# Seven gathered units fewer, 112 counted tiles more, and a gate on the gathers of a graph layer

## Chip, cores, metric

One core of one Trainium2 chip runs the kernel. The metric is device time in microseconds (us) of one execution, the median of the runs.

## What is computed

The reference is one graph layer with a residual and a layer norm, over 12500 nodes of 64 features and 400000 edges, which are sorted by `dst`:

```python
h  = x @ node_w.T                      # 12500 x 64
rf = edge_attr @ review_w.T            # 400000 x 64
m  = (h[src] + rf) * edge_weight
out = layernorm(x + segment_sum(m, dst, 12500))
```

The kernel takes both matrix products behind the sums: it sums weighted rows of `x` and of `edge_attr` by `dst`, and multiplies the sums by the weights at the end.

## The kernel before

The 400000 edges are 3125 tiles of 128. There are two ways to handle a tile, and both run side by side.

**Gathered tiles.** The first 1600 tiles form 100 *units* of 16 tiles (`UNITS`, `UT`). For each unit POOL (GpSimd) issues 16 indirect DMAs (line 512), each of which fetches 128 rows of `x` by `src` into one of four slots of the tile `rows` (`SLOTS`), while SyncE loads the unit's `edge_attr` rows beside them (line 432). TensorE then sums a unit with 32 small matmuls (`sum_unit`, line 1206) and one more that spreads its slots over 128 nodes (`multiply_unit`, line 1216). POOL begins a unit's gathers once the unit four before it has been summed (line 507, the semaphore `unit_summed`).

**Counted tiles.** The other 1525 tiles are not gathered. VectorE builds two one-hot matrices for a tile (`hot_key`, line 766, and `hot_lo`, line 767), TensorE multiplies them into a table of weights by source node and destination slot in PSUM (`count_ps`, line 1284, four matmuls of 344 columns), and ScalarE, or VectorE for tiles 3, 7 and 11 of a group, copies it into `counts` (lines 1088 and 777). Eighteen tiles (`GT`) form a *group*; there are 85 groups, the first with 13 tiles. At the end of a group `sum_x` multiplies `x` by the counts: 98 products of 126 columns, 196 matmul records (line 1311). It needs the whole group's counts, so it stands alone on TensorE at the end of the group. Each counted tile adds one to the semaphore `counted`.

**Steps.** A step is one group with the units that are summed in it. The list `STEPS` tells how many: `(1, 1, 1, 2, 1, 1, 1, 1, 1, 1, 2, 1, 1, 1)`, so 16 units to 14 steps. Each engine runs these 14 steps as the body of a loop, `ROUNDS` = 5 times, so a jump back stands between rounds (four of them). Then the same 14 steps follow once more without a loop (`TAIL_STEPS`): 84 steps in all, after group 0, which stands ahead of them. The first unit of a step is summed at its start; a second one behind tile 5. Every fourth unit begins a batch, whose indices are prepared in the step (`turn_batch`, in the middle of `sum_x`). Four units (`LATE_UNITS`) are left for the end, where their sums run behind the first part of the output.

**The end.** `multiply_out` and `finish` turn the sums into the output by blocks of eight columns of 128 nodes; the nodes that the late units may touch come last, in two blocks.

The order on every engine is written out by hand in `step_of`; semaphores alone join the engines. POOL's program between its start and the scaling of the output is nothing but gathers. The functions the diff touches:

Of the kernel before, what the change touches and what calls it, by code (L numbers as in the profile page):

```python
# [49 lines left out]
SLOTS = 4  # L50
BATCH = 4
CYCLE = 16
UNITS = 100
STEPS = (1, 1, 1, 2, 1, 1, 1, 1, 1, 1, 2, 1, 1, 1)
TAIL_STEPS = STEPS
LATE_UNITS = 4
PAD = 32
SUB = 8
BEGUN = 2
FAR = -1000.0  # L60
LN_EPS = 1e-5


def build(nc, x, src, dst, attr, weight, node_w, review_w, out):
# [5 lines left out]
    UNIT = UT * P  # L70
    COUNTED_FROM = UNITS * UNIT
    COUNTED = (EDGES - COUNTED_FROM) // P
    GROUPS = (COUNTED - 1) // GT + 1
# [6 lines left out]
    KEYS = HALF + EVEN  # L80
    ROUND_GROUPS = len(STEPS)
    ROUNDS = (GROUPS - 1 - len(TAIL_STEPS)) // ROUND_GROUPS
    BT = BATCH * UT
    BATCHES = (UNITS - 1) // BATCH + 1
    QUADS = P // PAD
# [3 lines left out]
    assert EDGES == ALL_CHUNKS * CHUNK and 2 * F == P  # L89
    assert sum(STEPS) == CYCLE and CYCLE == 4 * BATCH and SLOTS == BATCH  # L90
    assert GROUPS - 1 == ROUNDS * ROUND_GROUPS + len(TAIL_STEPS)
    assert UNITS == ROUNDS * CYCLE + sum(TAIL_STEPS) + LATE_UNITS
    assert ROUND_GROUPS % 2 == 0
    assert all(HOT_BUFS <= t + HOT_BUFS < GT for t in BY_DVE)
    assert GT0 >= HOT_BUFS and GT == 3 * HOT_BUFS and UNITS <= P and GROUPS <= P
    assert TILES == PARTS * PER_PART and WIN == 1 << WIN_SHIFT and P == 1 << LO_BITS
# [4 lines left out]

    late_rows = range(((UNITS - LATE_UNITS) * UNIT * NODES // EDGES - WIN) // P,
                      (UNITS * UNIT * NODES // EDGES + 2 * WIN) // P + 1)
    LATE_NODES = (late_rows[0] * P, (late_rows[-1] + 1) * P)
# [4 lines left out]
    blocks = [(h, until - h) for h, until in zip(edges, edges[1:])]  # L109
    BLOCKS = len(blocks)  # L110
    late = [b for b, (h, _) in enumerate(blocks) if h in late_rows]
    early = [b for b in range(BLOCKS) if b not in late]
    ACT_BLOCKS = len(early) // 2 + 1
# [4 lines left out]
    with ExitStack() as ctx:  # L118
# [6 lines left out]
        def sem(name):  # L125
            return ctx.enter_context(nc.semaphore(name))
# [56 lines left out]
        def part(at, np_, shape, dt=F32):  # L183
            size = 1
            for n in shape:
                size *= n
            flat = room[0:np_, at:at + size]
            flat = flat.bitcast(dt) if dt != F32 else flat
            return at + size, flat.rearrange("p (a b) -> p a b", a=shape[0])
# [13 lines left out]
        at, g_worst = part(at, 1, [1, 2])  # L203
        at, calm = part(at, 1, [4, LATE_UNITS])
        at, w_both = part(at, F, [1, 2 * F])
# [97 lines left out]
        counted = sem("counted")  # L303
# [38 lines left out]
        def tiles_before(g):  # L342
            return 0 if isinstance(g, int) and g == 0 else (g - 1) * GT + GT0
# [21 lines left out]
        def is_narrow(eng):  # L365

            return eng.value_load(flag_tab[0:1, 0:1], min_val=0, max_val=1)
# [9 lines left out]
        def unit_at(r, i):  # L377

            return Unit(r * CYCLE + i, i % CYCLE, r * BATCH + i // BATCH)
# [4 lines left out]

        def round_steps(r, steps=STEPS):

            i, adds = 0, r * (CYCLE + ROUND_GROUPS) + 1
            for n, size in enumerate(steps):
                units = [unit_at(r, k) for k in range(i, i + size)]
                begun = [k // BATCH for k in range(i, i + size) if k % BATCH == 0]  # L390
                batch = batch_at(r, begun[0] + 2) if begun else None
                if isinstance(r, int) and batch and batch.q >= BATCHES:
                    batch = None
                yield Step(r * ROUND_GROUPS + n + 1, (n + 1) % 2, units, batch, adds)
                i += size
                adds += size + 1

        tail_units = [unit_at(ROUNDS + i // CYCLE, i % CYCLE) for i in range(sum(TAIL_STEPS) + LATE_UNITS)]
        last_units = tail_units[-LATE_UNITS:]
        last_adds = ROUNDS * (CYCLE + ROUND_GROUPS) + sum(TAIL_STEPS) + len(TAIL_STEPS) + 1  # L400

# [13 lines left out]
        def _(sp):  # L415
# [11 lines left out]
            def load_attr(unit):  # L427

                s = unit.i % SLOTS
                if not isinstance(unit.u, int) or unit.u >= SLOTS:  # L430
                    sp.wait_ge(unit_summed, unit.u - SLOTS + 1 + BEGUN)
                sp.dma_start(rows[:, s, :, F:2 * F],
# [66 lines left out]

        @block.gpsimd  # L500
        def _(pool):
            def gather_unit(unit):

                s, c = unit.i % SLOTS, unit.i // BATCH
                pool.wait_ge(src_ready, unit.b + 1)
                if not isinstance(unit.u, int) or unit.u >= SLOTS:
                    pool.wait_ge(unit_summed, unit.u - SLOTS + 1 + BEGUN)

                pool.sem_inc(gathers_begun, 1)
                for t in range(UT):  # L510
                    k = unit.i % BATCH * UT + t
                    pool.indirect_dma_start(  # L512
                        out=rows[:, s, t, 0:F], out_offset=None, in_=x,
                        in_offset=bass.IndirectOffsetOnAxis(ap=src_cols[:, c, k:k + 1].bitcast(U32), axis=0),
                    ).then_inc(gathered[s], 16)
# [58 lines left out]
            for i in range(SLOTS):  # L574
                gather_unit(unit_at(0, i))
            pool.wait_ge(tables_ready, 1)
            with pool.If(is_narrow(pool) == 1):
                for i in range(SLOTS, CYCLE):
                    gather_unit(unit_at(0, i))
                with pool.Fori(1, ROUNDS) as r:  # L580
                    for i in range(CYCLE):
                        gather_unit(unit_at(r, i))
                for unit in tail_units:
                    gather_unit(unit)
            with pool.Else():

                for s in range(SLOTS):
# [12 lines left out]
        def _(dve):  # L600
            steps = 0

            def step(ins):

                nonlocal steps
                steps += 1
                ins.then_inc(dve_step, 1)
                dve.wait_ge(dve_step, steps)
# [19 lines left out]
            def make_unit_hot(unit):  # L628

                h, k = unit.i % 2, unit.i % BATCH * UT  # L630
                dve.wait_ge(batch_read, unit.b + 1)
                dve.wait_ge(unit_summed, unit.u - 1 + BEGUN)
                hot = unit_hot[h][:, :, 0:QUADS * PAD].rearrange("p q (j c) -> p q j c", j=QUADS)[:, :, :, 0:SPAN]
# [8 lines left out]
            def make_slot_hot(unit):  # L642

                k = unit.i % BATCH
                dve.wait_ge(batch_read, unit.b + 1)
                dve.wait_ge(unit_multiplied, unit.u - 1 + BEGUN)
                dve.tensor_scalar(slot_hot[unit.i % 2][:, :], column[:, :], slot_dst[:, unit.i // BATCH, k:k + 1],
                                  None, ALU.is_equal).then_inc(slot_hot_made, 1)

            def copy_unit(unit):  # L650

                dve.wait_ge(unit_summed, unit.u + 1 + BEGUN)
                dve.tensor_copy(unit_slots[unit.i % 2][:, :], unit_ps[:, 0:2 * F]).then_inc(unit_copied, 1)

            def add_unit(unit, before):

                base = dve.value_load(unit_tab[0:1, bass.ds(unit.u, 1)], min_val=0, max_val=NODES - 1)  # L657
                dve.wait_ge(added, before)
                dve.wait_ge(unit_multiplied, unit.u + 1 + BEGUN)
                dve.tensor_tensor(sums[:, bass.ds(base, WIN)], sums[:, bass.ds(base, WIN)], unit_window_ps, ALU.add  # L660
# [205 lines left out]
            step(dve.tensor_copy(part_f[:, 1:2], part_i[:, 1:2]))  # L866
            step(dve.tensor_scalar(part_f[:, 2:3], part_f[:, 1:2], float(SPAN), FAR, ALU.is_ge, ALU.mult))
            step(dve.tensor_tensor(part_f[:, 1:2], part_f[:, 1:2], part_f[:, 2:3], ALU.add))
# [59 lines left out]

            dst_of_late = u_rows[:, :, UNITS - LATE_UNITS:UNITS]
            dve.tensor_scalar(calm[:, 0, :], dst_of_late[:, 0, :], float(LATE_NODES[0]), None, ALU.is_ge)  # L930
# [19 lines left out]
            with dve.If(narrow == 1):  # L950
# [38 lines left out]

                def run_steps(r, after, steps=STEPS):  # L990

                    steps_ = list(round_steps(r, steps))
                    for at, next_ in zip(steps_, [*(s.units for s in steps_[1:]), after]):
                        step_of(at, next_[0:1])

                with dve.Fori(0, ROUNDS) as r:
                    run_steps(r, [unit_at(r + 1, 0)])
                run_steps(ROUNDS, last_units, TAIL_STEPS)

# [181 lines left out]
        def _(pe):  # L1181
# [179 lines left out]
            with pe.If(is_narrow(pe) == 1):  # L1361
# [26 lines left out]

                def run_steps(r, steps=STEPS):

                    batch = None
                    for at in round_steps(r, steps):
                        step_of(at, batch)
                        batch = at.batch
# [50 lines left out]
```

## Time and profile before

| | |
|---|---|
| median of 3 runs | 2820.18 us (2819.9 to 2824.21) |
| profiled execution | 2816.14 us, of it the span 2814.3 us |
| granted clock of TensorE | 0.99 of full speed |
| busy: TensorE / VectorE / POOL / ScalarE | 92% / 69% / 64% / 42% of the span |
| gathers | 1600 on POOL, 1794.1 us busy |

The span runs from the first to the last instruction; what lies around it is 1.84 us. A chain of work that ended last is followed back from the last instruction, step by step to what released it. The kernel's steps follow one another on TensorE, so the distance between the starts of two `sum_x` is the length of a step. A name like L1311 is a line of the kernel.

### The profile page before, as it was taken

What the parts mean: (1) busy time and instruction counts of PE and PEld (TensorE: products, weight loads), DVE (VectorE), ACT (ScalarE), POOL (GpSimd) and SP (SyncE); (2) the same over time, 40 slices, a digit from 0 to 9 for tenths busy, and PEclk for the clock granted to TensorE, in tenths of its full rate; (3) what the DMA queues carried; (4) which work ended last, traced back from release to release, by engine and by line L of the source; (5) the groups of instructions that cost most, each with busy time, mean ns of one, the idle gap of its engine ahead of it and who ended that gap; (6) DMA issues with size and microseconds to landing.
All of it is one profiled execution on the core that took longest, in us unless ns stands there. A gap on an engine that the chain in (4) does not pass through costs nothing.

```text
span 2814.3 us, 77626 instructions
## 1 busy us (share of the span) xinstructions
PE 2579.2 (92%) x29258; PEld 2329.9 (83%) x29259; DVE 1953.6 (69%) x4982; ACT 1170.8 (42%) x2015; POOL 1803.8 (64%) x1629
## 2 busy tenths in 40 slices
PE   4999999899999999999999999999999999999996
PEld 3888888888888888888888888888888888888886
DVE  7776767676677667677666676766776667676775
ACT  1444344344344343444433444334444344444444
POOL 7777667467557656656745756755765665664671
PEclk9999999999999999999999999999999999999998
DMA  7332233223223223223322322322322322232322
GB/s 137 65 67 59 60 63 63 50 61 66 52 60 65 54 52 70 61 53 64 66 50 61 64 51 62 65 53 56 67 55 60 63 62 51 64 65 49 69 55 51
DMA packets 483765, 173.10 MB, mean 62 GB/s; under 512 B 445105, under 2 KB 457584, under 8 KB 483186
## 3 DMA queue, kind: packets, MB, share of 16 engines
q1 hardware_dynamic: 225510, 59.73, 9.9%
q0 software_dynamic: 51200, 52.53, 9.9%
q10 hardware_dynamic: 206660, 55.53, 9.3%
q8 instruction: 253, 4.15, 0.6%
q14 instruction: 142, 1.16, 0.2%
HBM read 164.46 MB, written 3.20 MB: 60 GB/s over the span
## 4 chain that ended last, share of the span: by engine, by line
PE 60%; DVE 23%; issue 10%; ACT 4%; DVEq 1%; ACTq 1%; DMA 0%; SPq 0%; POOL 0%; POOLq 0%
PE x_sums_ps L1311 33%; PE count_ps L1284 19%; DVE hot_lo L767 10%; DVE hot_key L766 6%; DVE counts L777 6%; ACT counts L1088 4%; PE unit_ps L1206 4%; PE attr_ps L1268 2%; PE x_sums_ps L1319 1%; PE x_sums_ps L1320 1%; ACTq L1041 1%; DVEq L657 1%; PE x_sums_ps L1256 0%; PE x_sums_ps L1253 0%; DVE sums L919 0%
## 5 line engine op out<-in xcount | busy, mean ns | idle before, releaser
L512 POOL DMA_INDIRECT rows<-x,src_cols x1600 | 1794.1, 1121 | 952.8 <-issue 602.6
L1284 PE MATMUL count_ps<-hot_key,hot_lo 128*128 128x344 f32 x6100 | 1286.0, 343 | 103.8 <-DVE counts L777 56.1
L1088 ACT ACTIVATE counts<-count_ps 128x686 f32<-128x686 f32 x1273 | 998.1, 802 | 484.1 <-PE count_ps L1284 455.6
L766 DVE TENSOR_SCALAR hot_key<-count,cols 128x687 fp32r<-128x687 f16 x1525 | 881.7, 578 | 436.9 <-PE count_ps L1284 436.7
L1284 PEld LDWEIGHTS count_ps<-hot_key,hot_lo 128*128 128x128 f32 x6100 | 949.1, 191 | 270.7 <-DVE counts L777 105.3
L1311 PE MATMUL x_sums_ps<-counts,x_tab 128*64 128x126 f32 (+1 forms) x16660 | 921.2, 272 | 57.1 <-ACT counts L1088 56.1
L1311 PEld LDWEIGHTS x_sums_ps<-counts,x_tab 128*64 128x64 f32 x16660 | 895.5, 137 | 74.7 <-ACT counts L1088 72.1
L767 DVE SCALAR_TENSOR_TENSOR hot_lo<-count,cols 128x256 fp32r<-128x256 f16 x1525 | 728.4, 478 | 0.0
L1103 ACT ACTIVATE x_sums<-x_sums_ps 128x126 f32<-128x126 f32 (+1 forms) x85 | 23.5, 276 | 767.5 <-PE x_sums_ps L1311 767.5
L1268 PEld LDWEIGHTS attr_ps<-hot_rel,g_attr 128*128 128x128 f32 x1526 | 255.6, 192 | 9.8 <-issue 7.7
L1268 PE MATMUL attr_ps<-hot_rel,g_attr 128*128 128x14 f32 x1526 | 236.7, 230 | 2.2 <-DVE hot_lo L767 2.0
L813 DVE TENSOR_TENSOR sums<-sums,window_bank 128x128 f32 x85 | 24.5, 289 | 290.5 <-PE window_bank L1327 290.5
L777 DVE COPY counts<-count_ps 128x686 f32<-128x686 f32 x252 | 217.1, 861 | 0.8 <-PE count_ps L1284 0.8
L1206 PE MATMUL unit_ps<-rows,unit_hot 128*32 128x128 f32 x3200 | 111.9, 282 | 15.8 <-issue 11.3
L1206 PEld LDWEIGHTS unit_ps<-rows,unit_hot 128*32 128x32 f32 x3200 | 84.1, 112 | 32.6 <-issue 30.4
L1051 ACT ACTIVATE slot_dst<-attr_ps,part_f 128x4 f32<-128x4 f32 x25 | 6.6, 263 | 143.4 <-PE attr_ps L1192 143.4
L626 DVE CAST src_cols<-attr_ps 128x64 int32<-128x64 f32 x25 | 5.6, 225 | 85.1 <-ACT rel_cols L1052 85.1
L1068 ACT ACTIVATE slot_rel<-x_sums_ps,slot_no 126x1 f32<-126x1 f32 (+1 forms) x85 | 22.2, 262 | 96.5 <-PE x_sums_ps L1257 96.5
L1059 ACT ACTIVATE unit_slots<-unit_ps 128x128 f32<-128x128 f32 x96 | 26.6, 277 | 84.0 <-PE unit_ps L1206 84.0
L1253 PEld LDWEIGHTS x_sums_ps<-tile_first,spread 18*126 18x126 f32 (+1 forms) x170 | 24.7, 182 | 34.1 <-issue 17.8
L1253 PE MATMUL x_sums_ps<-tile_first,spread 18*126 18x1 f32 (+1 forms) x170 | 31.9, 255 | 16.1 <-DVE packed L752 16.1
L1216 PE MATMUL window_bank<-slot_hot,unit_slots 128*128 128x128 f32 x200 | 40.2, 283 | 0.9 <-DVE sums L660 0.8
(135 smaller groups left out, 1016.0 us busy)
## 6 DMA issues: line engine op xcount, KB each, us to landing
rows<-edge_attr SPq DMA_DIRECT2D x100, 512.0 KB
g_attr<-edge_attr ACTq DMA_DIRECT2D x84, 576.0 KB
rows<-x,src_cols POOLq DMA_INDIRECT x1600
out<-x_tab SPq DMA_DIRECT2D x10, 256.0 KB
g_idx<-src ACTq DMA_DIRECT2D x84, 9.0 KB
g_idx<-dst ACTq DMA_DIRECT2D x84, 9.0 KB
g_w<-edge_weight ACTq DMA_DIRECT2D x84, 9.0 KB
stage<-src SPq DMA_DIRECT2D x25, 32.0 KB
```

Of the source, the lines that this page charges most:

```text
L512: pool.indirect_dma_start(out=rows[:, s, t, 0:F], out_offset=None, in_=x, in_offset=bass.IndirectOffsetOnAxis(ap=src_cols[:, c, k:k + 1].b ...
L657: base = dve.value_load(unit_tab[0:1, bass.ds(unit.u, 1)], min_val=0, max_val=NODES - 1)
L766: dve.tensor_scalar(hot_key[h][:, :], count16[:, :], cols[odd][:, KEY, t:t + 1], None, ALU.is_equal)
L767: made = dve.scalar_tensor_tensor(hot_lo[h][:, :, :], count16[:, 0:P].unsqueeze(1).to_broadcast([P, 2, P]), cols[odd][:, LO, t:t + 1], col ...
L777: dve.tensor_copy(counts_of(t), count_ps_of(t)).then_inc(counts_copied, 1)
L1088: act.activation(counts_of(t), count_ps_of(t), ACT.Copy).then_inc(counts_read, 1)
L1206: done = pe.matmul(unit_ps[j * PAD:(j + 1) * PAD, 0:2 * F], hot[:, at:at + PAD], rows[:, s, q * QUADS + j, :], start=(q == 0), stop=(q == ...
L1216: done = pe.matmul(unit_window_ps, unit_slots[unit.i % 2][:, :], slot_hot[unit.i % 2][:, :], start=True, stop=True)
L1253: pe.matmul(turn_ps[0:nt * SPAN, REL_COL:REL_COL + 1], spread[0:nt, 0:nt * SPAN], tile_first[0:nt, 0:1], start=True, stop=True)
L1268: pe.matmul(attr_ps[0:(until - t) * F, t * SPAN:until * SPAN], g_attr[:, t:until, :].rearrange("p t f -> p (t f)"), hot_rel[odd][:, t:unti ...
L1284: last = pe.matmul(count_ps[b][:, a, 0:EVEN], hot_lo[h][:, i, :], hot_key[h][:, a * HALF:a * HALF + EVEN], start=(i == 0), stop=(i == 1))
L1311: done = pe.matmul(x_sums_ps[half * F:(half + 1) * F, 0:ns], x_tab[:, hi, :], counts[:, hi, 0:ns], start=(hi < 2), stop=(hi >= HI - 2))
```

## The change

It moves 7 units (112 tiles) from the gathered to the counted way: 93 units, 1637 counted tiles, 91 groups (the first of 17 tiles). `STEPS` becomes one unit to each of 16 steps; with 5 rounds and a tail of 10 steps that makes 90 steps, and three late units. And POOL waits, ahead of each unit's gathers from the fifth unit on, until tile 11 of the group three before that of the unit's sums is counted.

```diff
-UNITS = 100
-STEPS = (1, 1, 1, 2, 1, 1, 1, 1, 1, 1, 2, 1, 1, 1)
-TAIL_STEPS = STEPS
-LATE_UNITS = 4
+UNITS = 93
+STEPS = (1,) * CYCLE
+TAIL_STEPS = (1,) * 10
+LATE_UNITS = 3
...
+STEPS_AHEAD = 3
+BEGIN_AT = 11
...
-            def gather_unit(unit):
+            def counted_at(unit, r):
+
+                n = next(n for n in range(len(STEPS)) if sum(STEPS[:n + 1]) > unit.i)
+                g = r * ROUND_GROUPS + n + 1 - STEPS_AHEAD
+                g = min(g, GROUPS - 1) if isinstance(g, int) else g
+                return tiles_before(g) + BEGIN_AT
+
+            def gather_unit(unit, r=0):
...
                     pool.wait_ge(unit_summed, unit.u - SLOTS + 1 + BEGUN)
+                    pool.wait_ge(counted, counted_at(unit, r))
...
-                        gather_unit(unit_at(r, i))
+                        gather_unit(unit_at(r, i), r)
                 for unit in tail_units:
-                    gather_unit(unit)
+                    gather_unit(unit, unit.u // CYCLE)
```

## Rows read from the trace of the kernel before

**Rows 1.** The page's chain that ended last: shares of the span by line.
```profile
PE x_sums_ps L1311 33%; PE count_ps L1284 19%; DVE hot_lo L767 10%; DVE hot_key L766 6%; DVE counts L777 6%; ACT counts L1088 4%; PE unit_ps L1206 4%; PE attr_ps L1268 2%; PE x_sums_ps L1319 1%; PE x_sums_ps L1320 1%; ACTq L1041 1%; DVEq L657 1%; PE x_sums_ps L1256 0%; PE x_sums_ps L1253 0%; DVE sums L919 0%
```

**Rows 2.** The chain in order of time: start us, us, what (a sum_x each).
```profile
61.36 7.92 PE x_sums_ps L1311 x196
...
603.35 10.76 PE x_sums_ps L1311 x196
635.81 5.59 PE x_sums_ps L1311 x98
...
668.08 10.76 PE x_sums_ps L1311 x196
699.21 10.76 PE x_sums_ps L1311 x196
...
951.96 10.76 PE x_sums_ps L1311 x196
990.10 5.59 PE x_sums_ps L1311 x98
1022.73 10.76 PE x_sums_ps L1311 x196
...
2463.86 10.76 PE x_sums_ps L1311 x196
2495.27 10.76 PE x_sums_ps L1311 x196
...
2748.70 10.78 PE x_sums_ps L1311 x196
```

**Rows 3.** Timeline of one step's TensorE: the first two counted tiles.
```profile
1003.61 1.50 PE L1284 MATMUL count_ps<-hot_key,hot_lo 128*128 128x344 f32 x8
```

**Rows 4.** Timeline of POOL: first and last of one unit's 16 gathers.
```profile
1003.83 0.94 POOL L512 DMA_INDIRECT rows<-x,src_cols  x1 [14.44 <-PE unit_ps L1206]
...
1026.84 2.55 POOL L512 DMA_INDIRECT rows<-x,src_cols  x1 [0.30 <-issue]
```

**Rows 5.** The chain again: the sum of the unit gathered in Rows 4.
```profile
1098.42 1.01 PE unit_ps L1206 x32
```

**Rows 6.** Timeline, VectorE and POOL, in a stretch where POOL is idle until 517.46.
```profile
505.08 0.58 DVE L766 TENSOR_SCALAR hot_key<-count,cols 128x687 fp32r<-128x687 f16 x1
...
505.96 0.58 DVE L766 TENSOR_SCALAR hot_key<-count,cols 128x687 fp32r<-128x687 f16 x1
...
517.46 0.94 POOL L512 DMA_INDIRECT rows<-x,src_cols  x1 [12.57 <-PE unit_ps L1206]
```

**Rows 7.** Timeline, the same VectorE work beside the gathers of Rows 4.
```profile
1025.84 0.56 DVE L766 TENSOR_SCALAR hot_key<-count,cols 128x687 fp32r<-128x687 f16 x1
...
1026.73 0.56 DVE L766 TENSOR_SCALAR hot_key<-count,cols 128x687 fp32r<-128x687 f16 x1
```

**Rows 8.** The page's costliest groups: busy us, mean ns, idle before.
```profile
L766 DVE TENSOR_SCALAR hot_key<-count,cols 128x687 fp32r<-128x687 f16 x1525 | 881.7, 578 | 436.9 <-PE count_ps L1284 436.7
```

**Rows 9.** Lines 766 and 767 alone: ns min/median/max, first and last start.
```profile
L766 DVE TENSOR_SCALAR hot_key<-count,cols x1525: 554/569/821, 44.9 to 2743.0; 128x687 fp32r<-128x687 f16 x191
L767 DVE SCALAR_TENSOR_TENSOR hot_lo<-count,cols x1525: 464/476/506, 45.3 to 2743.5; 128x256 fp32r<-128x256 f16 x191
```

**Rows 10.** Timeline of TensorE in group 0: two pairs of counted tiles.
```profile
53.23 1.70 PE L1284 MATMUL count_ps<-hot_key,hot_lo 128*128 128x344 f32 x8
...
55.01 1.77 PE L1284 MATMUL count_ps<-hot_key,hot_lo 128*128 128x344 f32 x8
```

**Rows 11.** Timeline of the end: two output blocks on VectorE, two late units' sums.
```profile
2776.10 0.58 DVE L842 TENSOR_TENSOR x_tab<-x_tab,count_ps 128x448 f32<-128x448 f32 x1
...
2777.90 0.64 DVE L842 TENSOR_TENSOR x_tab<-x_tab,count_ps 128x512 f32<-128x512 f32 x1
...
2793.58 1.59 PE L1206 MATMUL unit_ps<-rows,unit_hot 128*32 128x128 f32 x32
...
2795.68 1.08 PE L1206 MATMUL unit_ps<-rows,unit_hot 128*32 128x128 f32 x32
```

## The prediction

> **What bounds the kernel now.** I read the page's chain first. It lies on the counted way: a third of the span is `sum_x`, and the counting matmuls with VectorE's one-hot matrices and the copies of the counts make up most of the rest; the gathers and their DMAs hold 0% of it, and the sums of units 4% [rows 1]. So what counts is how many groups there are and how long a step is. For that I took the chain in order of time, in which each `sum_x` shows as one long piece (or as two of 98 where a batch is turned in its middle), and measured from start to start [rows 2]:
>
> - a step with one unit: 699.21 − 668.08 = 31.13 us;
> - a step with two units: 635.81 − 603.35 = 32.46 us, so the second unit costs 1.33 us;
> - a batch, which lies behind the start of its step's `sum_x` and so shows in the next distance: 668.08 − 635.81 = 32.27 us, so 1.14 us;
> - a step behind a jump back: 990.10 − 951.96 = 38.14 us, so the jump costs 7.0 us;
> - a step with one unit in the tail: 2495.27 − 2463.86 = 31.41 us.
>
> Here is the point of the case: a second unit in a step moves 16 tiles for 1.33 us, a group counts 18 tiles for 31.13 us. Then I asked whether gathers disturb a step. One unit's gathers run from 1003.83, two microseconds behind the step's start, to 1026.84 + 2.55 = 1029.39 [rows 4], so they cover the whole counting stage; their unit is summed only at 1098.42 [rows 5], 69 us later. Nobody waits for them.
>
> **The change part by part.**
>
> *Rounds.* In each of five rounds two second units go and two steps with one unit come: 2 × 31.13 − 2 × 1.33 = +59.6 us, five times +298.0 us. Batches (four to a round) and jumps (four in all) stay as many.
>
> *Tail.* It falls from 14 steps to 10: 4 × 31.41 = 125.6 us go, with two second units (2.7 us) and one batch of three (1.1 us): −129.4 us. Steps together: +168.6 us.
>
> *Group 0* counts 17 tiles instead of 13. There a pair of tiles takes 55.01 − 53.23 = 1.78 us [rows 10], so four tiles cost +3.6 us. Its `sum_x` grows from 91 columns to 119. It takes 7.92 us with 91, and 10.76 us with the 126 of a full group [rows 2]: 2.84 / 35 × 28 = +2.3 us. Together +5.9 us; between 0, if the four tiles hide beside something, and 7.1 (four tiles plus a full `sum_x`).
>
> *End.* One late unit less: the last two sums stand 2795.68 − 2793.58 = 2.1 us apart [rows 11], so −2.1 us. The blocks of the output are cut anew, one more for the same nodes: between 0 and the 1.8 us from one block to the next (2777.90 − 2776.10) [rows 11]; the extra block is one column wide and I take 0.9 us. Together −1.2 us.
>
> *The gate.* POOL now waits until tile 11 of the group three ahead is counted. TensorE begins tile 0 at 1003.61 and `sum_x` at 1022.73 [rows 2, 3], so a tile takes about 1.06 us, and tile 11 lies some 12 us behind the first. Gathers that began at 1003.83 would begin at about 1015 to 1016, in the step behind the one that frees their slot. The wait holds up only the 16 gathers behind it, since nothing else stands in POOL's queue until the output; SyncE's loads don't pass through it. Who waits for the gathers is `sum_unit`. From the gate to the sums there are the rest of that step and two whole steps: about 18 + 2 × 31 = 80 us, against the 25.6 us that a unit's gathers take [rows 4]. So 55 us of cover stay and the wait costs 0. If the cover went, each microsecond of lateness would be paid in each step, 90 times. The third late unit has the least room: its gate opens some 7 us ahead of the last `sum_x`, which in the kernel before ran from 2748.70 to 2759.48 [rows 2]; its gathers would thus end some 8 us behind that, while late sums stood at 2793.58 and 2795.68 [rows 11]. No wait either.
>
> What can the gate give? Its effect is to leave tiles 4 to 11 of a group, about 8 of 18, without gathers beside them. The trace has no counting stage without gathers, so I bound it. From below: VectorE makes pairs of one-hot matrices behind the stage as well, with POOL idle a pair each 505.96 − 505.08 = 0.88 us [rows 6], beside gathers each 1026.73 − 1025.84 = 0.89 us [rows 7]. The gain is then nothing. From above: `hot_key` takes 578 ns in the mean and 554 at least [rows 8, 9], `hot_lo` 476 in the median and 464 at least [rows 9]. If gathers cause all of both differences, on all 18 tiles, and all of it is on the path, that is 18 × 36 ns = 0.65 us a step, 58 us in 90 steps. For 8 of 18 tiles it is 0.29 us, 26 us. A loss of the same kind is excluded by nothing but the rows with equal pitch. I take 0, the pitch of rows 6 and 7.
>
> There is a rule against taking 0. The Trainium skill, in "SBUF — State Buffer", section "Who interferes with whom", says that VectorE in a two-port mode and GpSimd take one port pair by an exclusive lock, and whoever comes second is blocked for the other's whole instruction; it names scalar-operand operations, `hot_key`'s kind, among those that can enter such modes. By that rule `hot_key` could wait up to a gather's 0.94 us. The trace agrees only in a few: the longest is 821 ns, the median 15 ns above the least.
>
> *Sum.* 168.6 + 5.9 − 1.2 + 0 = +173.3 us. The profiled execution took 2816.14 us, so it becomes 2989.4; the median of the runs lies 4.0 us above the profiled execution, and I forecast 2993 us.
>
> **The rivals.**
>
> *Steps as now* (forecast): 2993 us.
>
> *The gate shortens the steps a little.* Gathers hold VectorE up when both run, and eight quiet tiles give time back. For it: the spread of `hot_key` up to 821 ns [rows 9]. Against it: equal pitch [rows 6, 7]. Time: 26 us less, 2967; with all 58 us, 2935.
>
> *Faster than before.* The gathers are what stretches the counting stage, and the gate lets it run at TensorE's pace. From tile 0 to `sum_x` a step takes 1022.73 − 1003.61 = 19.1 us [rows 2, 3]; at the pace of group 0, 0.89 us a tile [rows 10], it would be 16.0. If all of the 3.1 us went in each of the 90 steps, 279 us would come back: 2714 us. It decides the sign from 173 / 90 = 1.9 us a step. Against it: even free of gathers in 8 of 18 tiles a step gains 1.4 us by this price, 2869 us, so the tiles that still run beside gathers would have to gain too; and group 0 had gathers beside it as well.
>
> *Slower still.* The rounds' steps run at the tail's pace, because the loop's body is longer and POOL's waits more: 0.28 us × 80 = 22 us, 3015. Or the gate makes a gather late; with 55 us of cover that takes gathers three times as long as any seen.
>
> *The gate does nothing:* it would not bind if gathers began later anyway. They begin at the step's start today [rows 4], so it binds; and if it didn't, the time would be the forecast's.
>
> **How the numbers follow.** Steps as now 0.73, a little shorter 0.13, faster than before 0.05, slower still 0.09. The range takes in the gate's middle bound and half of what lies beyond it, and the tail's pace in the rounds: 2955 to 3013 us. What a measurement tells from no change is about 0.2%, 5.6 us. Faster by more than that needs nearly all of the third case: 0.04; within 0.2%: 0.01; slower 0.95.
>
> **What would show it.** In the changed kernel's chain: 91 `sum_x`; single steps at 31.1 us from start to start (31.0 to 31.2 says that the gate gives nothing, 30.8 and below that it does, 29.2 and below that I am wrong in sign); rounds some 59.6 us longer; four jumps of about 7 us; `sum_x` of group 0 about 10.2 us long. On POOL: a unit's first gather some 12 us behind the step's first tile, released by the counting line, and an idle stretch ahead of it. A wait of TensorE ahead of a unit's sums for anything gathered would refute the cover. The mean of `hot_key` falling towards 554 ns without shorter steps would say that the gathers did hold VectorE up, but off the path.

## The result: slower by 7.0%, 26 us beyond the forecast

The changed kernel takes 3018.93 us (median; 3011.21 to 3025.74) against 2820.19: ratio 1.0701, interval 1.0687 to 1.0716. The forecast was 2993, its range 2955 to 3013. The direction held; the time lies above the range. The profiled execution of the changed kernel took 3014.36 us, its span is 3012.1 us, so the spans differ by 197.8 us, where the sum said 173.3.

The chain of the changed kernel by line, from its page:

```profile
PE x_sums_ps L1321 33%; PE count_ps L1294 17%; DVE hot_lo L777 10%; DVE hot_key L776 6%; DVE counts L787 5%; ACT counts L1098 4%; PE unit_ps L1216 3%; PE attr_ps L1278 1%; PE x_sums_ps L1329 1%; ACTq L1051 1%; PE x_sums_ps L1330 1%; DMA counts<-dst 1%; DVEq L667 1%; PE x_sums_ps L1266 0%; PE x_sums_ps L1263 0%
```

Against [rows 1] the order is almost the same, the lines are ten higher, and one entry is new: 1% for a DMA that loads `dst`. That is the first clue. The chain in order of time (start us, us, what) of the changed kernel answers to [rows 2]:

```profile
4.74 19.15 DMA counts<-dst
...
77.23 11.86 PE x_sums_ps L1321 x196
...
550.81 10.76 PE x_sums_ps L1321 x196
581.92 10.76 PE x_sums_ps L1321 x196
621.73 5.59 PE x_sums_ps L1321 x98
...
653.93 10.76 PE x_sums_ps L1321 x196
...
685.49 10.76 PE x_sums_ps L1321 x196
716.80 10.76 PE x_sums_ps L1321 x196
...
2946.77 10.78 PE x_sums_ps L1321 x196
```

Two steps with one unit are 581.92 − 550.81 = 31.11 and 716.80 − 685.49 = 31.31 us long; 31.13 was assumed. The step behind a jump back is 621.73 − 581.92 = 39.81 us instead of 38.14. And the first `sum_x` begins at 77.23 instead of 61.36.

Cut at the end of the first `sum_x` and at the end of the last:

| part of the span | before | after | change | forecast |
|---|---|---|---|---|
| start, with group 0 | 69.28 | 89.09 | +19.8 | +5.9 |
| steps | 2690.2 | 2868.5 | +178.3 | +168.6 |
| of them the four steps behind a jump | 156.0 | 163.0 | +7.0 | 0 |
| end | 54.8 | 54.5 | −0.3 | −1.2 |

The steps behind a jump are measured here from one copy of `x_sums` on ScalarE (line 1113, before 1103) to the next, with their batch: 38.50, 39.26, 38.96 and 39.27 us before, 40.93, 40.86, 40.60 and 40.58 after.

**The start.** VectorE's first reduction over the units' `dst` rows, before and after, from the timelines (start us, us, instruction, in brackets the idle time before it and what ended it):

```profile
12.85 2.29 DVE L893 TENSOR_REDUCE counts<-counts 100x16 f32<-100x2048 int32 x1 [0.80 <-DMA counts<-dst]
```
```profile
23.91 2.28 DVE L903 TENSOR_REDUCE counts<-counts 93x16 f32<-93x2048 int32 x1 [10.32 <-DMA counts<-dst]
```

The same instruction starts 11.06 us later, and behind 10.32 us of waiting for a DMA with fewer bytes. The stretches of the changed kernel while the load runs (us, each engine's busy time, granted clock, share of the 16 DMA engines, GB/s):

```profile
6.00:12.00 6.00, 1.97 (x10) 1.81 (x10) 3.57 (x20) 1.71 (x3) 0.31 (x1) 1.00 1.07 184
12.00:24.00 12.00, 0.87 (x6) 0.68 (x5) 0.32 (x3) 0.43 (x2) 9.26 (x10) 1.00 0.56 108
```

From 12 us on only half of the DMA engines' time is used, while VectorE waits for one load. In the trace's packets the 93 rows of 8192 B take 46.4 us together between 5.8 and 23.2 us, 2.7 at a time; before, 100 rows take 53.8 us between 5.8 and 12.0, 8.6 at a time. So only a few rows were under way at once. The Trainium skill, in "DMA: Bandwidth & Descriptors", section "Why a DMA increments its semaphore by 16 and not by 1", says that a copy uses the largest number of engines up to 16 that divides the slowest dimension of both its sides: 10 for 100 partitions, its own example; for 93 rows that makes 3. The counts of packets in flight agree with it.

**The jump.** TensorE in the step behind the first jump, before and after (timeline):

```profile
515.55 1.08 PE L1206 MATMUL unit_ps<-rows,unit_hot 128*32 128x128 f32 x32 [2.82 <-issue]
...
516.83 0.27 PE L1320 MATMUL x_sums_ps<-fold,attr_sums 128*126 128x64 f32 x1
518.00 0.26 PE L1320 MATMUL x_sums_ps<-fold,attr_sums 128*126 128x64 f32 x1 [0.89 <-issue]
```
```profile
596.03 0.64 PE L1216 MATMUL unit_ps<-rows,unit_hot 128*32 128x128 f32 x15 [3.36 <-issue]
598.76 0.65 PE L1216 MATMUL unit_ps<-rows,unit_hot 128*32 128x128 f32 x8 [2.09 <-issue]
```

Before, TensorE stops for 2.82 us at the jump and once more for 0.89 us, behind 35 matmuls; at the other three jumps that second stop is 0.4 us or less. After, it stops for 3.36 us, does 15 of a unit's 32 matmuls and stops for another 2.09 us; both stops end on nothing that a semaphore shows. All four jumps of the changed kernel have the second stop at that same place, 1.6 to 2.1 us long, and their first stop is 3.3 to 3.7 us long instead of 2.8.

**The gate** binds as forecast: a unit's gathers begin at 614.43, released by the counting line, after 17.0 us of idle POOL, and `hot_key` hardly changes, 575 ns in the mean against 578 [rows 8]:

```profile
614.43 1.04 POOL L522 DMA_INDIRECT rows<-x,src_cols  x1 [17.00 <-PE count_ps L1294]
```
```profile
L776 DVE TENSOR_SCALAR hot_key<-count,cols 128x687 fp32r<-128x687 f16 x1637 | 941.5, 575 | 479.7 <-PE count_ps L1294 478.9
```

### The profile page after: what moved, and what is told of

Its sections match the earlier page's. It is cut to its first block, busy times and chain, and to the rows that moved or that the text cites. A ratio compares the mean times of both kernels' runs of the same rounds, so it can differ in the third digit from the quotient of the medians.

```text
span 3012.1 us, 81786 instructions
## 1 busy us (share of the span) xinstructions
PE 2744.4 (91%) x30833; PEld 2480.8 (82%) x30834; DVE 2066.8 (69%) x5267; ACT 1243.5 (41%) x2136; POOL 1659.0 (55%) x1518
## 4 chain that ended last, share of the span: by engine, by line
PE 58%; DVE 24%; issue 11%; ACT 5%; DVEq 1%; ACTq 1%; DMA 1%; SPq 0%; POOLq 0%; POOL 0%
PE x_sums_ps L1321 33%; PE count_ps L1294 17%; DVE hot_lo L777 10%; DVE hot_key L776 6%; DVE counts L787 5%; ACT counts L1098 4%; PE unit_ps L1216 3%; PE attr_ps L1278 1%; PE x_sums_ps L1329 1%; ACTq L1051 1%; PE x_sums_ps L1330 1%; DMA counts<-dst 1%; DVEq L667 1%; PE x_sums_ps L1266 0%; PE x_sums_ps L1263 0%
## 5 line engine op out<-in xcount | busy, mean ns | idle before, releaser
L522 POOL DMA_INDIRECT rows<-x,src_cols x1488 | 1648.8, 1108 | 1306.7 <-PE count_ps L1294 854.6
L1294 PE MATMUL count_ps<-hot_key,hot_lo 128*128 128x344 f32 x6548 | 1376.0, 343 | 112.3 <-DVE counts L787 56.3
L1098 ACT ACTIVATE counts<-count_ps 128x686 f32<-128x686 f32 x1367 | 1065.7, 802 | 515.5 <-PE count_ps L1294 503.1
L776 DVE TENSOR_SCALAR hot_key<-count,cols 128x687 fp32r<-128x687 f16 x1637 | 941.5, 575 | 479.7 <-PE count_ps L1294 478.9
L1294 PEld LDWEIGHTS count_ps<-hot_key,hot_lo 128*128 128x128 f32 x6548 | 1017.1, 191 | 292.0 <-DVE counts L787 126.3
L1321 PE MATMUL x_sums_ps<-counts,x_tab 128*64 128x126 f32 (+1 forms) x17836 | 989.3, 272 | 61.2 <-ACT counts L1098 60.2
L1321 PEld LDWEIGHTS x_sums_ps<-counts,x_tab 128*64 128x64 f32 x17836 | 962.3, 137 | 80.0 <-ACT counts L1098 77.4
L777 DVE SCALAR_TENSOR_TENSOR hot_lo<-count,cols 128x256 fp32r<-128x256 f16 x1637 | 781.3, 477 | 0.0
L1278 PEld LDWEIGHTS attr_ps<-hot_rel,g_attr 128*128 128x128 f32 x1638 | 274.2, 192 | 5.1 <-issue 2.5
L1329 PEld LDWEIGHTS x_sums_ps<-fold,x_sums 128*126 128x126 f32 x182 | 27.7, 192 | 19.2 <-issue 18.6
```

What stands on the lines that cost most here:

```text
L522: pool.indirect_dma_start(out=rows[:, s, t, 0:F], out_offset=None, in_=x, in_offset=bass.IndirectOffsetOnAxis(ap=src_cols[:, c, k:k + 1].b ...
L776: dve.tensor_scalar(hot_key[h][:, :], count16[:, :], cols[odd][:, KEY, t:t + 1], None, ALU.is_equal)
L777: made = dve.scalar_tensor_tensor(hot_lo[h][:, :, :], count16[:, 0:P].unsqueeze(1).to_broadcast([P, 2, P]), cols[odd][:, LO, t:t + 1], col ...
L1098: act.activation(counts_of(t), count_ps_of(t), ACT.Copy).then_inc(counts_read, 1)
L1278: pe.matmul(attr_ps[0:(until - t) * F, t * SPAN:until * SPAN], g_attr[:, t:until, :].rearrange("p t f -> p (t f)"), hot_rel[odd][:, t:unti ...
L1294: last = pe.matmul(count_ps[b][:, a, 0:EVEN], hot_lo[h][:, i, :], hot_key[h][:, a * HALF:a * HALF + EVEN], start=(i == 0), stop=(i == 1))
```

## Experiments

Theory: the step sum was right; what it lacked are the load's shape (11 us) and the jumps (7 us), and the gate is worth nothing. Rivals: the gate costs or gives; the start is late for its size; the longer loop body makes a longer jump.

**One load as two** (in the changed kernel):

```diff
-sp.dma_start(u_dst, dst[0:COUNTED_FROM]...)
+for u0, u1 in ((0, 80), (80, 93)):
+    sp.dma_start(u_dst[u0:u1, :, :], dst[u0 * UNIT:u1 * UNIT]...)
```

> The changed kernel with the load of the units' dst rows (93 rows of 8192 B) issued as two loads, of 80 and of 13 rows. Theory: the one load of 93 rows went over few DMA engines (it took until 23.9 us where the 100 rows of before were there at 12.85 us), so two loads give about 11 us back at the start: 1st reduction of these rows on VectorE at 12 to 14 us instead of 23.9, time 3019 - 11 = 3008 us. Rival: the start is late for another reason (the longer loads of the groups' rows, 16 and 17 rows more of attributes): the first reduction stays near 23 us and the time near 3019 us.

3004.6 us, ratio to before 1.0666 (1.065 to 1.0682), and the reduction starts at 14.44 with no wait for a DMA:

```profile
14.44 2.27 DVE L905 TENSOR_REDUCE counts<-counts 93x16 f32<-93x2048 int32 x1
```

The reduction starts 9.5 us earlier. The span falls by 10.7 us, from 3012.1 to 3001.4; the first `sum_x`, 10.2 us long instead of 11.9, has a part in that. The reverse in the kernel before, `((0, 93), (93, 100))`:

> The kernel before, with 100 units as it was, but its load of 100 rows issued as two loads, of 93 and of 7 rows. Same bytes. Theory of the row count: the first reduction moves from 12.85 us to about 24 us and the time from 2820 to about 2831 us. Rival (the row count doesn't matter): no change, 2820 us.

2831.22 us, ratio 1.004 (1.0026 to 1.0054):

```profile
24.73 2.29 DVE L895 TENSOR_REDUCE counts<-counts 100x16 f32<-100x2048 int32 x1 [12.72 <-DMA counts<-dst]
```

The same 100 rows, cut at 93, cost 11.7 us. Both directions hold: it is the row count, not the bytes or the neighbours.

**The gate.** Without it in the changed kernel:

```diff
-                    pool.wait_ge(counted, counted_at(unit, r))
```

> The changed kernel without the wait for the counted tiles ahead of the gathers; all else stays. Theory (the gate gives and costs nothing): single steps stay at 31.1 us, jumps back stay at 40.6 to 40.9 us, time within 5 us of 3019 us. Rival one (the gate makes the jumps longer): jumps fall to about 39.0 us, time about 3012 us. Rival two (the gate gives time in the steps): steps rise by up to 0.65 us, time up to 3075 us.

3015.48 us, ratio 1.0701 (1.0684 to 1.0717), the changed kernel's own. The steps behind a jump stay at 40.15 to 41.18 us. The other way, the gate alone in the kernel before (the same lines, 100 units):

> The kernel before (100 units, 84 steps) with the gate alone: gathers wait for tile 11 of the group three ahead. Theory (it gives and costs nothing): 2820 us, within 5 us. Rival (it shortens steps as the prediction's rival had it): down to 2762 us at most, 84 steps by 0.65 us. Rival (two units in one step come too late behind a gate): TensorE waits in the steps with two units, each late microsecond 12 times.

2819.93 us, ratio 0.9999 (0.999 to 1.0008). So the gate neither gives nor costs, to 0.1%, and all of the 7% belongs to the units.

**The jump.** In the changed kernel, ahead of the loop, where TensorE is idle:

```diff
+for _ in range(12):
+    pe.matmul(count_ps[1][:, 0, 0:P], ident[:, :], ident[:, :], start=True, stop=True)
 pe.wait_ge(pool_made, 8)
```

> The changed kernel with 12 products of the identity with itself on TensorE, into a part of PSUM that nothing reads, placed at the start where TensorE is idle for over 20 us: they move TensorE's later instructions by 48 places. At a jump back the changed kernel's TensorE stops a second time after 15 of the 32 small products of a unit (30 instructions), the kernel before only after some 70, and instruction transfers run at that moment. Theory (where the loop's start lies within the blocks in which instructions are brought): with the shift the second stop moves far behind the jump or goes, the jumps' steps fall from 40.7 to 39.0 us or below, four of them, time 7 us or more below 3019 us. Rival (the longer body makes the jump longer, wherever it lies): the jumps' steps stay at 40.6 to 40.9 us, time 3019 us.

3003.79 us, ratio 1.0652 (1.0637 to 1.0666). The four steps take 35.15, 37.92, 35.17 and 38.00 us, and the unit's matmuls run through (timeline, the second of the jumps):

```profile
1103.56 1.57 PE L1216 MATMUL unit_ps<-rows,unit_hot 128*32 128x128 f32 x32 [3.00 <-issue]
```

That is 16.7 us less in the four, more than expected. No jump has a second stop any more, and the first is 2.9 to 3.1 us long again, which makes 9.9 us. The rest goes with the granted clock: behind each jump of the changed kernel it fell to 0.50, here it did so behind the second and the fourth jump, and not behind the first and the third. The stretches behind the first and the second:

```profile
597.00:600.00 3.00, 2.97 (x44) 2.67 (x35) 0.74 (x2) 1.29 (x4) 1.18 (x2) 1.00 0.35 80
```
```profile
1104.00:1107.00 3.00, 3.00 (x32) 2.62 (x25) 0.00 (x0) 0.56 (x2) 0.96 (x2) 0.50 0.29 60
```

All steps together fall by 9.6 us, since the other steps rose by 7.1; 5.5 us of that stand in three steps of 33.94, 34.13 and 32.55 us, and in each of them the granted clock falls to 0.50 for a while. Why it falls there is open. The products have a side effect, too: the granted clock is 0.50 from 22 to 57 us, where TensorE works 3.4 of 35 us; the first `sum_x` begins 0.8 us earlier all the same.

In the kernel before, with 9 such products:

> The kernel before with 9 such products, a shift of 36 places. Theory (place of the loop's start): the second stop comes after some 30 instructions as in the changed kernel, and the jumps' steps rise from 39.0 to about 40.7 us, time 2820 + 7 = 2827 us. Rival (length of the body): they stay at 39.0 us, time 2820 us.

2828.85 us, ratio 1.0032 (1.002 to 1.0044); the four take 40.63, 41.20, 41.01 and 40.72 us, and the second stop is there, behind 18 of the 32:

```profile
517.18 0.84 PE L1206 MATMUL unit_ps<-rows,unit_hot 128*32 128x128 f32 x18 [3.82 <-issue]
519.96 1.07 PE L1206 MATMUL unit_ps<-rows,unit_hot 128*32 128x128 f32 x14 [1.94 <-issue]
```

The body of that loop is as long as it was, and its jumps are as long as those of the changed kernel; so it isn't the length of the body that makes them long. What is shown is that the length of a jump depends on where the loop's code lies. It repeats where TensorE's code is the same: the four steps take 163.0, 163.4 and 163.6 us together in the changed kernel, without its gate and with its load in two, and 156.0, 154.7 and 155.4 in the kernel before, with its load cut at 93 and with the gate. That TensorE waits for instructions is argued: transfers of the instruction queues, 16384 B each, run at those moments (at 592.57 and 596.29 in the changed kernel), the work behind the second stop begins 1.3 to 1.5 us after the end of one at all four jumps, and no semaphore ends the stops.

**Both mended** (two loads and the shift, in the changed kernel):

> The changed kernel with both: the load of 93 rows as 80 and 13, and the shift of TensorE's instructions by 48 places. Theory (the forecast's sum of steps was right, and what it lacked were the load's few engines and the second stop at the jumps): steps together 2859 us instead of 2868, first reduction at 12 to 15 us, time 3019 - 11 - 9.5 = 2998 us, within 5 us; the forecast was 2993. Rival (the two overlap, or a third cost of the same size is hidden): above 3005 us.

2985.34 us, ratio 1.0578 (1.0563 to 1.0592): 13 us below what I expected, and outside the 5 us that I gave. Its span is 2986.8 us, 25.3 less than that of the changed kernel: 11.0 at the start, 14.3 in the steps (13.3 of them in the four behind a jump, at 36.38 to 37.85 us). The expectation had taken off 11 and 9.5 us, both from single executions; by the medians the separate gains were 14.3 and 15.1 us, 29.4 together, against 33.6 with both. The jumps also vary by up to 3 us from one to the next in one execution, with the clock behind them, which the expectation left out. With both mended the kernel stands 8 us under the forecast; the rival, a third cost of the same size, is out. That its span, 172.5 us above that of the kernel before, lies so near the sum's 173.3 is in part luck: the four steps behind a jump are 6.3 us shorter than before, where the sum had 0, and the start is 8.9 us longer, where it had 5.9.

**The other way: 107 units**, the price of a unit and a step put to the test in the kernel before:

```diff
-UNITS = 100
-STEPS = (1, 1, 1, 2, 1, 1, 1, 1, 1, 1, 2, 1, 1, 1)
-TAIL_STEPS = STEPS
+UNITS = 107
+STEPS = (1, 1, 2) * 4
+TAIL_STEPS = (1, 1, 1, 1, 1, 2)
```

and the load as `((0, 96), (96, 107))`.

> The other way: 107 units, steps (1, 1, 2) four times over, six rounds and a tail of (1, 1, 1, 1, 1, 2), so 79 groups and 78 steps, the first group of 9 tiles; no gate; the load of the units' dst rows in two, of 96 and 11 rows. Theory (a second unit costs 1.33 us, a step 31.13 us, a batch 1.14 us, a jump 7.0 us): 72 x 31.13 + 6 x 31.4 + 25 x 1.33 + 25 x 1.14 + 5 x 7.0 = 2527 us of steps against 2689 by the same sum for the kernel before, so -162 us, and -6 us in group 0: about 2652 us. Rival (POOL becomes the bound: 16 units to a round at 22 to 26 us each are 352 to 416 us, a round is 387 us): TensorE waits for gathers, up to 29 us a round, 2652 to 2826 us.

2651.15 us, ratio 0.94 (0.9385 to 0.9414), 1 us from the expected 2652: the fastest version here. Its chain (start us, us, what):

```profile
701.04 10.76 PE x_sums_ps L1313 x196
733.51 10.76 PE x_sums_ps L1313 x196
764.64 5.59 PE x_sums_ps L1313 x98
...
796.90 10.76 PE x_sums_ps L1313 x196
```

A step with two units from start to start is 733.51 − 701.04 = 32.47 us, with one 764.64 − 733.51 = 31.13, one behind a batch 796.90 − 764.64 = 32.26, as in [rows 2]. The parts agree less closely than the time. The steps fall by 164.9 us, where 162 were expected, and in them errors cancel: the five steps behind a jump took 36.5 to 38.0 us with their batch, where the sum's terms make 39.3, and the other 73 some 0.1 us more each. The end grew by 5.8 us, which the sum left out. The span falls by 164.4 us and the median by 169.1, so that the time came out to 1 us is in part luck. POOL still waits for slots 42 times, 133.5 us together, so it is not the bound yet:

```profile
POOL rows L514 <- PE unit_ps L1208: 133.5, 42, 10.2
```

## Why the prediction was wrong

**Right, by the runs.** The price of a step and of a second unit: the same two numbers gave the steps of the 107 units to 3 us of 165, with smaller errors that cancel. The gate at 0, of both signs of the rival, by two runs. The cover: TensorE never waits for anything gathered. *Faster than before* is out: quiet tiles 4 to 11 changed no step. The lock rule of the Trainium skill ("SBUF — State Buffer", "Who interferes with whom") has no price in the time here: the ratio for the gate alone is 0.9999. `hot_key` itself shows a small one. In the changed kernel it takes 578 ns in the mean and 827 at most where it overlaps a gather on POOL (909 of them), and 571 ns in the mean and 583 at most where it doesn't (728). So a gather costs it 7 ns in the mean, not the gather's 0.94 us; whether that is the lock no run here shows.

**Wrong, first step: *Group 0*, "Together +5.9 us".** It was to be the whole of what the start costs, and measured +19.8. The step counted TensorE's four tiles and the first `sum_x`, and put the loads that stand ahead of them at nothing, without a reason. But `UNITS` is also the row count of a load that stands first in the changed kernel's chain, and 93 rows arrive later than 100: +11.1 us, and 0.4 more on the way to the first counted tile. The rule of the Trainium skill that is cited above stood ready; I looked for rules about what was moved, not about the shapes that follow from a number. The terms that the step did name were a little small: four tiles cost 19.37 − 14.97 = 4.4 us from the first counting matmul to `sum_x` (57.86 to 77.23, before 46.39 to 61.36), instead of 3.6; and the first `sum_x` took 11.86 us instead of 10.2. (The step's upper bound of 7.1 is 6.4 by the rows that it names, four tiles plus a full `sum_x`.) The length of `sum_x` is a matter of the clock in that execution:

```profile
75.00:77.20 2.20, 1.19 (x12) 0.88 (x11) 0.08 (x1) 1.82 (x6) 1.66 (x2) 1.00 0.27 57
77.20:80.00 2.80, 2.77 (x33) 2.80 (x35) 2.77 (x8) 0.00 (x0) 2.19 (x3) 0.59 1.07 223
80.00:83.00 3.00, 3.00 (x52) 3.00 (x50) 3.00 (x8) 0.00 (x0) 2.39 (x3) 0.81 0.12 22
```

TensorE was busy 1.19 of 2.20 us, and the granted clock then fell to 0.59, most of a stretch at the lower of its two levels (1.2 instead of 2.4 GHz). With the load cut in two, and without the gate, the same `sum_x` took some 10.2 us at full clock, as forecast; with both mended 11.9 again. TensorE stood idle for 1.04 us right ahead of it in all four, so what made the clock fall in two of them is open.

**Wrong, second step: *Rounds*, "Batches (four to a round) and jumps (four in all) stay as many".** They did stay as many; that they stay as long was assumed without a row. 7.0 of the 9.7 us that the steps lie above the sum are there. "Slower still" had the sign, but its mechanism, the rounds' steps at the tail's pace, is wrong: steps with one unit and without a batch in the rounds take 31.18 us in the mean (60 of them), and the gate, its other half, is not late.

The remaining 2.7 us in 86 steps (0.03 us each) and 0.9 us at the end are below what I would look for. The range was too narrow above because both ends were built from the steps alone: the jumps had no bounds, and those of group 0 did not go into it. Nor are its ends quite what they are said to take in: half of the way from 2967 to 2935 is 2951, not 2955, and the tail's pace was 3015, not 3013.

## What to carry to other kernels

When a constant changes, list every shape that is worked out from it, loads included, and look at how each new row count divides: 93 instead of 100 rows made a load of 744 KB 11 us later, and cutting it at 80 gave 9.5 us of that back. Price work by what one more of it adds in its own step (here 1.33 us for a second unit against 31.13 us for a group), then put that price to the test in the other direction; it may be where the gain is. In a loop that is run a few times, a jump back is a term with an error of its own: 35 to 41 us for the same step.

## What was not expected of the hardware

The placing of TensorE's code moved the whole kernel by 0.3 to 0.5%: 9 idle products ahead of the loop cost 2820.27 → 2828.85 us, 12 in the other kernel saved 3018.93 → 3003.79. At each jump of both kernels the granted clock fell as well. In the changed kernel, ahead of and behind the second stop:

```profile
592.70:596.00 3.30, 0.00 (x0) 0.00 (x0) 0.00 (x0) 0.28 (x1) 2.66 (x3) 1.00 0.17 32
596.00:599.00 3.00, 0.87 (x23) 0.61 (x27) 0.00 (x0) 0.00 (x0) 1.12 (x2) 0.59 0.15 30
599.00:602.00 3.00, 3.00 (x26) 2.62 (x19) 0.00 (x0) 0.55 (x2) 0.00 (x0) 0.50 0.19 42
```

TensorE does nothing for 3.3 us at full grant, works 0.87 of the next 3.0 us, and then runs at half the clock when its work is back; so a jump costs more than its stops. With the code shifted, the two jumps without such a fall took 35.2 us, the two with it 37.9 and 38.0.
